# Cross-attention and FP4 FFN in one kernel: Ctx transposed by DMA as two 16-bit planes from the fourth batch on, with new instruction orders

## The chip, the cores and the metric

One Trainium2 chip, one of its cores. The metric is the device time of one execution in microseconds; where several executions were measured, their median stands. The engines are TensorE (PE, with its weight loads PEld), VectorE (DVE), ScalarE (ACT), GpSimd (POOL) and SyncE (SP), which here issues every DMA.

## What is computed

For 16 batches of 256 rows with 512 columns, x and Ctx in fp32:

```
def _L0_xattn_ref(q, k, v):            # q = layernorm(x), k = v = Ctx
    scaled = jnp.einsum('bsd,bse->bde', q, k) * scale
    attn = jax.nn.softmax(scaled, axis=1)
    out = jnp.einsum('bde,bse->bsd', attn, v)
...
    gate_up = jnp.einsum('bsh,oh->bso', x, w_gu)      # FP4 weights, scales per group of 128
    gate, up = (gate_up[..., :I], gate_up[..., I:])   # I = 1408
    h = jax.nn.silu(gate) * up
    y = jnp.einsum('bsi,hi->bsh', h, w_down)
    rms = jnp.sqrt(jnp.mean(y * y, axis=-1, keepdims=True) + EPS)
    return y / rms
x = x + _L0_xattn_ref(_layernorm(x, axis=-1), ctx_2048, ctx_2048)
x = x + _L0_ffn_ref(_layernorm(x, axis=-1), ...)
```

The attention runs over the feature dimension: scores are 512 x 512 per batch, summed over the batch's 256 rows, and the output needs Ctx with its 512 features on the partitions, that is Ctx transposed.

## The kernel before, in words

**Tiling.** A batch is (a, b), with a the macro batch (0 to 7) and b its half (0 or 1); its number is q = 2a + b. A batch has J = 2 row tiles of 128 rows, a macro batch RT = 4 (512 rows). The 512 features are G = 4 groups of 128, the 1408 hidden ones T = 11 tiles of 128. An fp32 product is made in three passes from operands split into a high and a low part (`three_passes`, lines 359 to 361), the gate-up product in two fp16 passes (lines 429 and 430).

**Attention of a batch.** LayerNorm (VectorE `ln1`, `normalise1`; ScalarE `var_1`, `xn_high`; GpSimd `rstd_1`, `xn_low`); Ctx is split by `ctx_high` (ScalarE, line 1386) and `ctx_low` (GpSimd, line 1779); `scores(a, b, e)` makes 128 x 512 scores in psA with six passes, for e = 0 to 3; `maximum`, `exponent` (ScalarE, an Exp and a copy exp_hi) and `exp_low` turn them into weights. `turn_ctx(a, b, pair)` (PE, line 395) transposes four 128 x 128 fp32 blocks of Ctx into psA, two calls a batch; `ctxT_high` (ScalarE, line 1415) and `split_ctxT` (VectorE, line 932) read psA, scale by the inverse sum and write the two parts of ctxT. `mix(a, b, j, e)` is three passes into psA, eight calls a batch; `residual` adds x. Then `ln2` and `normalise2`, which writes into ctx_sb; `xn2_high` and `xn2_low` make fp16 parts, and SP turns them with transposing DMAs (`turn_xn2`, lines 308 and 311), four of 128 KB a batch, into xT.

**FFN of a macro batch m.** `group_sum(m, t, n)`, n = 0 to 7, makes one 128 x 512 sum of a weight group in one of three PSUM banks psG, in turn; it waits until the sum three before it was scaled. Even n are scaled by ScalarE (`scale_even`, line 1434), odd n by VectorE (`scale_odd`, line 964), into part_a and part_b; GpSimd adds the parts (`add_parts`), ScalarE takes `tanh`, VectorE `silu` and `times_up`, ScalarE and GpSimd split h (`h_high`, `h_low`). `down(m, t, rt)` is three passes into psD. At the end `squares`, `mean_squares` (line 982), `inverse_rms` and `finish` (line 995), and SP stores the macro batch (`store`, line 296), 1 MB.

**Order.** Each engine runs a list of such steps written out by hand: a start (lines 670 to 870 for PE), then `ffn(m, attend, ahead)` for m = 1 to 7. In `ffn(m)` the attention of batch (m+1, 1) and then of (m+2, 0) is threaded between sums and downs, so that of the attention of a macro batch the even half is done two FFNs ahead and the odd half one. Each engine works its list strictly in order, and semaphores join the lists; a step that waits holds up all behind it on its engine. SP's list (lines 324 to 351) holds loads, stores and transposing DMAs, in one queue. In macro batch m it runs: `store(m-1)`, which waits for the fourth `finish`; `next_x(m+1, 1)`, load of x after the residual of batch (m+1, 1); `turn_xn2(m+1, 1)`; `next_ctx(m+1, 1)`; `next_x(m+2, 0)`; `next_ctx(m+2, 0)`; `turn_xn2(m+2, 0)`.

Of the kernel before, what the change touches and what calls it, by code (L numbers as in the profile page):

```python
# [25 lines left out]
U32 = mybir.dt.uint32  # L26
ALU = mybir.AluOpType
# [13 lines left out]
def xattn_ffn_kernel(nc, x, ctx_in, gu_packed, gu_scales, dn_packed, dn_scales, out):  # L41
# [22 lines left out]
    with es:  # L64
# [24 lines left out]
        dn_codes = sb("dn_codes", [P, G * (I // 8), 2], U32)  # L89
        dn_magnitudes = sb("dn_magnitudes", [P, 1, 2, CHUNK_WORDS], U32)  # L90
# [59 lines left out]

        def is_first(m):

            return isinstance(m, int) and m == 0
# [49 lines left out]
        ctx_turned = sem("ctx_turned")  # L203
        ctxT_hi_done = sem("ctxT_hi_done")
# [78 lines left out]
        def _(sp):  # L283
# [71 lines left out]
        def _(pe):  # L355
# [130 lines left out]
            def ffn(m, attend, ahead):  # L486
# [3 lines left out]
                group_sum(m, 0, 2)  # L490
                down(m - 1, 9, 1)
                group_sum(m, 0, 3)
                group_sum(m, 0, 4)
                group_sum(m, 0, 5)
                down(m - 1, 9, 2)
                group_sum(m, 0, 6)
                group_sum(m, 0, 7)
                down(m - 1, 9, 3)
                group_sum(m, 1, 0)
                group_sum(m, 1, 1)  # L500
                group_sum(m, 1, 2)
# [4 lines left out]
                down(m - 1, 10, 2)  # L506
                group_sum(m, 1, 5)
                group_sum(m, 1, 6)
                down(m - 1, 10, 3)
                group_sum(m, 1, 7)  # L510
                group_sum(m, 2, 0)
                if attend:
                    scores(m + 1, 1, 0)
                group_sum(m, 2, 1)
# [7 lines left out]
                group_sum(m, 2, 7)  # L522
                down(m, 0, 0)
                group_sum(m, 3, 0)
                group_sum(m, 3, 1)
                down(m, 0, 1)
                if attend:
                    scores(m + 1, 1, 2)
                group_sum(m, 3, 2)
                group_sum(m, 3, 3)  # L530
                group_sum(m, 3, 4)
                down(m, 0, 2)
                group_sum(m, 3, 5)
                group_sum(m, 3, 6)
                group_sum(m, 3, 7)
                if attend:
                    scores(m + 1, 1, 3)
                down(m, 0, 3)
                down(m, 1, 0)
                group_sum(m, 4, 0)  # L540
                group_sum(m, 4, 1)
                group_sum(m, 4, 2)
                down(m, 1, 1)
                down(m, 1, 2)
                if attend:
                    turn_ctx(m + 1, 1, 0)
                group_sum(m, 4, 3)
                group_sum(m, 4, 4)
                group_sum(m, 4, 5)
                down(m, 1, 3)  # L550
                group_sum(m, 4, 6)
                group_sum(m, 4, 7)
                down(m, 2, 0)
                if attend:
                    turn_ctx(m + 1, 1, 1)
                group_sum(m, 5, 0)
                group_sum(m, 5, 1)
                down(m, 2, 1)
                down(m, 2, 2)
                if attend:  # L560
                    mix(m + 1, 1, 0, 0)
                    mix(m + 1, 1, 0, 1)
                    mix(m + 1, 1, 0, 2)
                group_sum(m, 5, 2)
                group_sum(m, 5, 3)
                group_sum(m, 5, 4)
                if attend:
                    mix(m + 1, 1, 0, 3)
                down(m, 2, 3)
# [3 lines left out]
                if attend:  # L573
                    mix(m + 1, 1, 1, 0)
                down(m, 3, 0)
                if attend:
                    mix(m + 1, 1, 1, 1)
# [3 lines left out]
                if attend:  # L581
                    mix(m + 1, 1, 1, 2)
                down(m, 3, 1)
                if attend:
                    mix(m + 1, 1, 1, 3)
                group_sum(m, 6, 3)
                group_sum(m, 6, 4)
                down(m, 3, 2)
                group_sum(m, 6, 5)
                group_sum(m, 6, 6)  # L590
# [1451 lines left out]
```

## Time and profile before

| What | Value |
|---|---|
| time, median of 3 runs (lowest, highest) | 804.05 us (803.61, 804.10) |
| time of the profiled execution | 803.18 us |
| its span, first to last instruction | 801.4 us |
| mean granted TensorE clock | 0.996 of full speed |
| DMA | 35.41 MB, q1 15.6% of the 16 engines' span |

The span is shown in the profile as busy time of each engine, as waits, as groups of instructions by line, and as a timeline. An engine's busy time is the union of its instructions; matmuls are pipelined and their ends are modelled, so start times say more of PE than ends. "issue" is time in which an engine waited for nothing that the profile shows. SPq is SP's DMA queue.

### The profile page before, as it was taken

To read this page: it belongs to the slowest core of one execution; us is meant where nothing else is said; L and a number is where in the kernel's file an instruction comes from. 1 tells how busy PE (TensorE), PEld (TensorE's weight loads), DVE (VectorE), ACT (ScalarE), POOL (GpSimd) and SP (SyncE) were. 2 spreads that over 40 slices of the span, in tenths; PEclk is the share of its full clock that TensorE was granted. 3 is DMA by queue.
4 is the path that set the end of the run, shared out by engine and by line. 5 is a ranking of instruction groups with operands and counts; after the bars stand their busy time and mean duration, and the time that the engine had idled before them with its cause. 6 is when DMAs were issued, how large, how long until landed. Compare 5 with 4: busy or idle time off the path is not lost.

```text
span 801.4 us, 11360 instructions
## 1 busy us (share of the span) xinstructions
PE 764.9 (95%) x3497; PEld 480.1 (60%) x3497; DVE 605.4 (76%) x989; ACT 529.6 (66%) x1010; POOL 611.6 (76%) x484
## 2 busy tenths in 40 slices
PE   3876999999999999999999999999999999999997
PEld 2653666655666566665666656665666656554554
DVE  5677987788677976879767886779768786767764
ACT  3676775668575875748766685758757486557663
POOL 3768897788767977889777887679778896676565
PEclk9999999999999999999999999999999999999999
DMA  5032011141002210130101410022101201010101
GB/s 160 27 80 52 28 22 58 21 112 53 1 32 75 53 54 27 20 100 22 45 27 23 109 54 0 31 77 52 54 27 20 59 9 46 3 25 4 50 0 54
DMA packets 51334, 35.41 MB, mean 44 GB/s; under 512 B 38462, under 2 KB 38985, under 8 KB 51273
## 3 DMA queue, kind: packets, MB, share of 16 engines
q1 hardware_dynamic: 51273, 34.68, 15.6%
q8 instruction: 28, 0.46, 0.2%
q14 instruction: 33, 0.27, 0.1%
HBM read 17.89 MB, written 8.39 MB: 33 GB/s over the span
## 4 chain that ended last, share of the span: by engine, by line
PE 86%; DVE 5%; ACT 3%; issue 2%; POOL 2%; DMA 1%; SPq 0%; DVEq 0%; ACTq 0%; POOLq 0%
PE psG L429 18%; PE psG L430 17%; PE psD L361 10%; PE psD L359 10%; PE psD L360 10%; PE psA L359 7%; PE psA L361 6%; PE psA L360 6%; PE psA L395 1%; DVE part_a L964 1%; DMA ctx_sb<-in_ctx_dram 1%; DVE h L978 1%; POOL xn_lo L1771 1%; DVE part_b L964 1%; ACT gateupT L1462 1%
## 5 line engine op out<-in xcount | busy, mean ns | idle before, releaser
L1802 POOL TENSOR_TENSOR gate_up<-part_a,part_b 128x512 f32<-128x512 f32 x176 | 245.2, 1393 | 136.0 <-DVE h L972 91.6
L429 PE MATMUL psG<-xT_hi,gateupT 128*128 128x512 f16 x704 | 270.0, 384 | 7.3 <-issue 3.4
L430 PE MATMUL psG<-xT_lo,gateupT 128*128 128x512 f16 x704 | 266.9, 379 | 0.0
L1434 ACT ACTIVATE part_a<-psG,gu_scale 128x512 f32<-128x512 f32 x176 | 120.4, 684 | 97.8 <-PE psG L430 74.2
L359 PE MATMUL psD<-down_hi,h_hi 128*128 128x512 f32 x352 | 177.6, 505 | 0.4 <-POOL h_lo L1807 0.4
L964 DVE SCALAR_TENSOR_TENSOR part_b<-psG,gu_scale,part_b 128x512 f32<-128x512 f32 x176 | 131.2, 746 | 55.3 <-ACT part_b L1434 28.5
L964 DVE SCALAR_TENSOR_TENSOR part_a<-psG,gu_scale,part_a 128x512 f32<-128x512 f32 x176 | 130.9, 744 | 46.8 <-ACT part_a L1434 35.1
L429 PEld LDWEIGHTS psG<-xT_hi,gateupT 128*128 128x128 f16 x704 | 68.2, 97 | 139.6 <-issue 73.1
L1434 ACT ACTIVATE part_b<-psG,gu_scale 128x512 f32<-128x512 f32 x176 | 120.0, 682 | 47.1 <-PE psG L430 46.2
L361 PE MATMUL psD<-down_lo,h_hi 128*128 128x512 f32 x352 | 139.1, 395 | 0.0
L360 PE MATMUL psD<-down_hi,h_lo 128*128 128x512 f32 x352 | 138.1, 392 | 0.0
L1807 POOL TENSOR_TENSOR h_lo<-h,h_hi 128x512 fp32r<-128x512 f32 x88 | 116.1, 1319 | 7.7 <-ACT h_hi L1446 7.5
L430 PEld LDWEIGHTS psG<-xT_lo,gateupT 128*128 128x128 f16 x704 | 69.5, 99 | 44.1
L1785 POOL TENSOR_TENSOR exp_lo<-work,exp_hi 128x512 fp32r<-128x512 f32 x64 | 82.6, 1292 | 8.8 <-ACT exp_hi L1403 8.6
L359 PEld LDWEIGHTS psD<-down_hi,h_hi 128*128 128x128 f32 x352 | 66.6, 189 | 31.2 <-POOL h_lo L1807 1.2
L972 DVE SCALAR_TENSOR_TENSOR h<-tanh_g,gate_up 128x512 f32<-128x512 f32 x88 | 72.9, 829 | 9.0 <-POOL h_lo L1807 4.9
L361 PEld LDWEIGHTS psD<-down_lo,h_hi 128*128 128x128 f32 x352 | 66.1, 188 | 15.4
L360 PEld LDWEIGHTS psD<-down_hi,h_lo 128*128 128x128 f32 x352 | 66.7, 189 | 11.4
L978 DVE TENSOR_TENSOR h<-h,gate_up 128x512 f32<-128x512 f32 x88 | 66.9, 760 | 3.9 <-POOL gate_up L1802 1.4
L1446 ACT ACTIVATE h_hi<-h 128x512 fp32r<-128x512 f32 x88 | 55.1, 626 | 21.3 <-DVE h L978 14.4
L913 DVE TENSOR_REDUCE neg_max<-psA 128x1 f32<-128x512 f32 x58 | 39.8, 686 | 24.2 <-PE psA L361 23.1
L1398 ACT ACTIVATE work<-psA,neg_max 128x512 f32<-128x512 f32 x58 | 39.6, 684 | 27.8 <-DVE neg_max L913 27.6
(98 smaller groups left out, 1153.6 us busy)
## 6 DMA issues: line engine op xcount, KB each, us to landing
x_sb<-in_x_dram SPq DMA_DIRECT2D x16, 512.0 KB, 3.5
ctx_sb<-in_ctx_dram SPq DMA_DIRECT2D x16, 512.0 KB, 3.8
out_dram<-x SPq DMA_DIRECT2D x7, 1024.0 KB, 4.3
out_dram<-x SPq DMA_DIRECT2D x4, 256.0 KB, 2.0
gu_words<-_ffn_gate_up_packed_dram SPq DMA_DIRECT2D x1, 704.0 KB, 7.2
xT_hi<-xn_hi SPq DMA_TRANSPOSE x32, 2.5
xT_lo<-xn_lo SPq DMA_TRANSPOSE x32, 2.5
dn_words<-n_L_ffn_down_packed_dram SPq DMA_DIRECT2D x1, 352.0 KB, 5.2
```

The lines of the kernel that those rows point to most:

```text
L359: nc.tensor.matmul(bank, s_hi, m_hi, start=first, stop=False)
L360: nc.tensor.matmul(bank, s_lo, m_hi, start=False, stop=False)
L361: return nc.tensor.matmul(bank, s_hi, m_lo, start=False, stop=last)
L429: nc.tensor.matmul(sum_bank(m, t, n)[:, :], w, xT_hi[m % 2][:, g, :], start=True, stop=False)
L430: nc.tensor.matmul(sum_bank(m, t, n)[:, :], w, xT_lo[m % 2][:, g, :], start=False, stop=True).then_inc(group_sums, 1)
L964: nc.vector.scalar_tensor_tensor(out=part, in0=sum_bank(m, t, n)[:, :], scalar=gu_scale[:, g, k, t:t + 1], in1=part, op0=ALU.mult, op1=ALU ...
L972: nc.vector.scalar_tensor_tensor(out=h[:, :], in0=tanh_g[:, :], scalar=1.0, in1=gate_up[:, 0, :], op0=ALU.add, op1=ALU.mult).then_inc(silu ...
L978: nc.vector.tensor_tensor(h[:, :], h[:, :], gate_up[:, 1, :], ALU.mult).then_inc(h_done, 1)
L1434: nc.scalar.activation(part, sum_bank(m, t, n)[:, :], ACT.Copy, scale=gu_scale[:, g, k, t:t + 1]).then_inc(even_scaled, 1)
L1785: nc.gpsimd.tensor_tensor(exp_lo[:, e, :], work[:, e % 2, :], exp_hi[:, e, :].bitcast(F32), ALU.subtract).then_inc(exp_lo_done, 1)
L1802: nc.gpsimd.tensor_tensor(gate_up[:, k, :], part_a[:, k, :], part_b[:, k, :], ALU.add).then_inc(gate_up_done, 1)
L1807: nc.gpsimd.tensor_tensor(h_lo[:, t % HBUF, :], h[:, :], h_hi[:, t % HBUF, :].bitcast(F32), ALU.subtract).then_inc(h_lo_done, 1)
```

## The change

Batches with q = 2a + b >= 3 no longer run `turn_ctx` on PE. For each row tile j ScalarE copies the 512 fp32 words of Ctx, seen as 1,024 values of 16 bits, into two planes, one of the low and one of the high halves (`split_planes`). SP transposes both planes of a row tile with one transposing DMA of 256 KB, eight blocks of 128 x 128 (`turn_planes`). When both row tiles have landed, ScalarE puts the halves together again, two feature groups at a time (`join_planes`), in ctx_sb, where the fp32 words of the transposed Ctx then stand; `ctxT_high` and `split_ctxT` read them there instead of in psA. The planes lie where the FP4 codes of the down weights lay, so the first `split_planes` waits until all weights are turned. `turn_planes(m+1, 1)` stands in SP's list between `store(m-1)` and `next_x(m+1, 1)`, and `turn_planes(m+2, 0)` between that and `turn_xn2(m+1, 1)`; `turn_planes(1, 1)` comes ahead of `turn_xn2(1, 0)`.

```diff
         down_lo = sb("down_lo", [P, T, D], F32R)
-        dn_codes = sb("dn_codes", [P, G * (I // 8), 2], U32)
-        dn_magnitudes = sb("dn_magnitudes", [P, 1, 2, CHUNK_WORDS], U32)
+        with ExitStack() as scratch:
+            dn_codes = scratch.enter_context(nc.sbuf_tensor("dn_codes", [P, G * (I // 8), 2], U32))
+            dn_magnitudes = scratch.enter_context(nc.sbuf_tensor("dn_magnitudes", [P, 1, 2, CHUNK_WORDS], U32))
+        ctx_planes = sb("ctx_planes", [P, J, 2, D], U16)
+        planesT = sb("planesT", [P, 2, G, ROWS_PER_BATCH], U16)
+        after_planes = sb("after_planes", [P, G * (I // 8) * 2 + 2 * CHUNK_WORDS - 2 * J * D], U32)
         gu_scale = sb("gu_scale", [P, G, 2, T], F32)
...
+        FIRST_BY_DMA = 3
+
+        def by_dma(a, b):
+
+            return a * 2 + b >= FIRST_BY_DMA
...
+        def joined(b):
+
+            return ctx_sb[b][:, :, :].rearrange("p j d -> p (j d)").rearrange("p (e s) -> p e s", e=G)
...
+            def turn_planes(a, b):
+
+                n = a * 2 + b - FIRST_BY_DMA
+                if later(n):
+                    sp.wait_ge(ctx_joined, n * 2)
+                for j in range(J):
+                    sp.wait_ge(planes_done, n * J + j + 1)
+                    sp.dma_start_transpose(planesT[:, :, :, j * P:(j + 1) * P].rearrange("p h e s -> p (h e) s"),
+                                           ctx_planes[:, j, :, :].rearrange("p h d -> p (h d)")).then_inc(planesT_landed, 16)
...
             for a, b in ((0, 0), (0, 1), (1, 0)):
                 next_x(a, b)
+                if (a, b) == (1, 0):
+                    turn_planes(1, 1)
                 turn_xn2(a, b)
                 next_ctx(a, b)
             for m in range(MACROS):
                 if m > 0:
                     store(m - 1)
                 if m + 1 < MACROS:
+                    if m > 0:
+                        turn_planes(m + 1, 1)
                     next_x(m + 1, 1)
+                    if m + 2 < MACROS:
+                        turn_planes(m + 2, 0)
                     turn_xn2(m + 1, 1)
                     next_ctx(m + 1, 1)
                 if m + 2 < MACROS:
...
             def split_ctxT(a, b, pair):
 
                 q = a * 2 + b
-                dve.wait_ge(ctx_turned, q * 2 + pair + 1)
+                if not by_dma(a, b):
+                    dve.wait_ge(ctx_turned, q * 2 + pair + 1)
...
                     e = 2 * pair + k
-                    nc.vector.scalar_tensor_tensor(out=ctxT_lo[:, e, :], in0=bank(a, b, pair)[:, k * 256:(k + 1) * 256],
+                    turned = joined(b)[:, e, :] if by_dma(a, b) else bank(a, b, pair)[:, k * 256:(k + 1) * 256]
+                    nc.vector.scalar_tensor_tensor(out=ctxT_lo[:, e, :], in0=turned,
                                                    scalar=inv_sum[:, e:e + 1], in1=ctxT_hi[:, e, :].bitcast(F32),
                                                    op0=ALU.mult, op1=ALU.subtract).then_inc(ctxT_lo_done, 1)
...
+            def split_planes(a, b, j):
+
+                n = a * 2 + b - FIRST_BY_DMA
+                act.wait_ge(ctx_loaded[b], a * 16 + 16)
+                if n == 0:
+                    act.wait_ge(weights_turned, 3 * T)
+                else:
+                    act.wait_ge(planesT_landed, n * J * 16)
+                words = ctx_sb[b][:, j, :].bitcast(U16).rearrange("p (d h) -> p h d", h=2)
+                nc.scalar.activation(ctx_planes[:, j, :, :], words, ACT.Copy).then_inc(planes_done, 1)
+
+            def join_planes(a, b, pair):
+
+                q = a * 2 + b
+                n = q - FIRST_BY_DMA
+                act.wait_ge(planesT_landed, (n + 1) * J * 16)
+                act.wait_ge(ctx_lo_done, q * J + J)
+                words = joined(b)[:, 2 * pair:2 * pair + 2, :].bitcast(U16).rearrange("p e (s h) -> p h e s", h=2)
+                nc.scalar.activation(words, planesT[:, :, 2 * pair:2 * pair + 2, :],
+                                     ACT.Copy).then_inc(ctx_joined, 1)
...
             def ctxT_high(a, b, pair):
 
                 q = a * 2 + b
-                act.wait_ge(ctx_turned, q * 2 + pair + 1)
+                if by_dma(a, b):
+                    act.wait_ge(ctx_joined, (q - FIRST_BY_DMA) * 2 + pair + 1)
+                else:
+                    act.wait_ge(ctx_turned, q * 2 + pair + 1)
                 if pair == 0:
                     act.wait_ge(inv_sum_done, q + 1)
                     if later(q * J):
                         act.wait_ge(mix_done, q * J)
                 for k in range(2):
                     e = 2 * pair + k
-                    nc.scalar.activation(ctxT_hi[:, e, :], bank(a, b, pair)[:, k * 256:(k + 1) * 256], ACT.Copy,
+                    turned = joined(b)[:, e, :] if by_dma(a, b) else bank(a, b, pair)[:, k * 256:(k + 1) * 256]
+                    nc.scalar.activation(ctxT_hi[:, e, :], turned, ACT.Copy,
                                          scale=inv_sum[:, e:e + 1]).then_inc(ctxT_hi_done, 1)
```

The lists of all four engines are written anew, with the same steps but for those named; the diffs of these lists are left out here. The stretches of the new `ffn` that matter, in which (t, n) is a sum or its scaling and d(t, rt) is a down:

```
PE     (2,6) (2,7) (3,0) d(0,0) d(0,1) scores(m+1,1,2) (3,1) (3,2) d(0,2) (3,3) (3,4) (3,5) d(0,3) d(1,0) (3,6) (3,7)
       (4,0) d(1,1) scores(m+1,1,3) (4,1) (4,2) (4,3) d(1,2) (4,4) (4,5) d(1,3) d(2,0) (4,6) (4,7) d(2,1) d(2,2)
       (5,0) (5,1) (5,2) d(2,3) mix(m+1,1,0,0) mix(m+1,1,0,1) (5,3)
       ...
       (6,6) d(3,3) (6,7) scores(m+2,0,1) (7,0) (7,1) d(4,0) d(4,1) (7,2) (7,3) (7,4) scores(m+2,0,2) d(4,2)
       (7,5) (7,6) (7,7) d(4,3) scores(m+2,0,3) (8,0) (8,1)
ScalarE (3,0) split_planes(m+1,1,1) h_high(1) (3,2) tanh(2) (3,4) exponent(m+1,1,2) (3,6) (4,0) tanh(3) h_high(2)
       join_planes(m+1,1,0) (4,2) exponent(m+1,1,3) (4,4) join_planes(m+1,1,1) (4,6) ctxT_high(m+1,1,0)
       ctxT_high(m+1,1,1) ctx_high(m+2,0,0) (5,0)
       ...
       (6,6) split_planes(m+2,0,1) (7,0) exponent(m+2,0,1) h_high(5) tanh(6) (7,2) (7,4) join_planes(m+2,0,0)
       exponent(m+2,0,2) (7,6) join_planes(m+2,0,1)
VectorE (2,7) finish(m-1,2) times_up(1) finish(m-1,3) (3,1)
```

At the start PE's new list turns the scales after the first `turn_ctx`, turns the weights' first part only after `turn_ctx(0, 1, 1)`, and has `scores(1, 0, 2)` ahead of `group_sum(0, 0, 0)`, while before the change it came after the first three sums.

## Rows read from the trace of the kernel before

**Rows 1.** The page, busy times: engine, us (share of the span) xinstructions.

```profile
PE 764.9 (95%) x3497; PEld 480.1 (60%) x3497; DVE 605.4 (76%) x989; ACT 529.6 (66%) x1010; POOL 611.6 (76%) x484
```

**Rows 2.** PE's timeline, 296.5 to 298.2 us: start, us, engine, line, operation.

```profile
296.54 0.38 PE L429 MATMUL psG<-xT_hi,gateupT 128*128 128x512 f16 x1
296.76 0.38 PE L430 MATMUL psG<-xT_lo,gateupT 128*128 128x512 f16 x1
...
297.66 0.60 PE L395 MATMUL psA<-ident,ctx_sb 128*128 128x128 f32 x4
298.09 0.38 PE L429 MATMUL psG<-xT_hi,gateupT 128*128 128x512 f16 x1
```

**Rows 3.** Chain that ended last, in order of time: start, us, what.

```profile
63.23 3.40 issue
...
275.29 0.72 DVE mean_sq L982
...
368.78 0.72 DVE mean_sq L982
```

**Rows 4.** Cut by stage, one macro batch: busy us (x), PEclk, DMA share, GB/s.

```profile
277.10:370.60 93.50, 93.35 (x422) 58.91 (x420) 72.89 (x118) 63.45 (x123) 75.52 (x59) 1.00 0.16 46
```

**Rows 5.** Waits of PE, whole run: us in total, times, longest us.

```profile
PE psG L395 <- ACT work L1398: 3.6, 3, 1.3
...
PE psG L429 <- DVE part_a L964: 1.9, 8, 0.6
...
PE psA L395 <- DVE ctxT_lo L932: 0.8, 1, 0.8
```

**Rows 6.** Groups by line, PE: shapes xcount | busy us, mean ns | idle before.

```profile
L395 PE MATMUL psA<-ident,ctx_sb 128*128 128x128 f32 x116 | 17.4, 272 | 0.8 <-DVE ctxT_lo L932 0.8
```

**Rows 7.** Groups by line, ScalarE, same columns.

```profile
L1434 ACT ACTIVATE part_a<-psG,gu_scale 128x512 f32<-128x512 f32 x176 | 120.4, 684 | 97.8 <-PE psG L430 74.2 <-POOL gate_up L1802 22.9
...
L1415 ACT ACTIVATE ctxT_hi<-psA,inv_sum 128x256 fp32r<-128x256 f32 x58 | 24.2, 469 | 9.6 <-PE psA L395 9.6
...
L1386 ACT ACTIVATE ctx_hi<-ctx_sb 128x512 fp32r<-128x512 f32 x32 | 19.7, 627 | 5.8 <-DMA ctx_sb<-in_ctx_dram 4.1 <-PE psA L361 1.7
```

**Rows 8.** ScalarE's timeline, 268 to 280 us.

```profile
268.29 0.62 ACT L1365 ACTIVATE xn_hi<-work 128x512 fp32r<-128x512 f32 x1
268.81 0.68 ACT L1434 ACTIVATE part_a<-psG,gu_scale 128x512 f32<-128x512 f32 x1
...
277.96 0.68 ACT L1398 ACTIVATE work<-psA,neg_max 128x512 f32<-128x512 f32 x1
...
279.30 0.67 ACT L1434 ACTIVATE part_a<-psG,gu_scale 128x512 f32<-128x512 f32 x1
```

**Rows 9.** Line 308, the transposing DMAs of xT_hi.

```profile
DMA to landing us min/median/max: 2.4/2.5/4.3
```

**Rows 10.** Timeline of SP's queue, 312 to 361 us.

```profile
312.77 0.37 SPq L285 DMA_DIRECT2D x_sb<-in_x_dram  x1
332.29 1.19 SPq L308 DMA_TRANSPOSE xT_hi<-xn_hi  x1
...
357.86 1.27 SPq L311 DMA_TRANSPOSE xT_lo<-xn_lo  x1
359.17 1.26 SPq L308 DMA_TRANSPOSE xT_hi<-xn_hi  x1
```

**Rows 11.** DMA from 332 to 335 us: busy tenths in 40 slices.

```profile
DMA  0000000000000000000179999998310000000900
```

**Rows 12.** The page, DMA issues: KB each, median us to landing.

```profile
out_dram<-x SPq DMA_DIRECT2D x7, 1024.0 KB, 4.3
```

**Rows 13.** Groups by line, VectorE, same columns as rows 6.

```profile
L978 DVE TENSOR_TENSOR h<-h,gate_up 128x512 f32<-128x512 f32 x88 | 66.9, 760 | 3.9 <-POOL gate_up L1802 1.4
...
L932 DVE SCALAR_TENSOR_TENSOR ctxT_lo<-psA,inv_sum,ctxT_hi 128x256 fp32r<-128x256 f32 x58 | 25.3, 478 | 10.6 <-ACT ctxT_hi L1415 10.6
```

More of the change, by code:

```diff
@@ L701, in _ @@
             mix(0, 1, 1, 3)
+            turn_weights(2)
+            scores(1, 0, 0)
             turn_weights(3)
-            scores(1, 0, 0)
             scores(1, 0, 1)
+            scores(1, 0, 2)
             group_sum(0, 0, 0)
@@ L707, in _ @@
             group_sum(0, 0, 2)
-            scores(1, 0, 2)
             group_sum(0, 0, 3)
@@ L745, in _ @@
+            group_sum(0, 3, 2)
+            group_sum(0, 3, 3)
+            turn_weights(5)
+            scores(1, 1, 0)
+            group_sum(0, 3, 4)
+            group_sum(0, 3, 5)
+            group_sum(0, 3, 6)
+            scores(1, 1, 1)
+            group_sum(0, 3, 7)
+            group_sum(0, 4, 0)
+            group_sum(0, 4, 1)
             down(0, 0, 0)
             down(0, 0, 1)
-            group_sum(0, 3, 2)
+            group_sum(0, 4, 2)
             down(0, 0, 2)
-            scores(1, 1, 0)
@@ L1166, in ffn @@
                 if ahead:
+                    split_ctxT(m + 2, 0, 0)
                     split_ctxT(m + 2, 0, 1)
@@ L1180, in ffn @@
                     ln2(m + 2, 0)
+                times_up(m, 9)
+                if ahead:
                     normalise2(m + 2, 0, 0)
@@ L1475, in ffn @@
                     ctx_high(m + 1, 1, 0)
+                    split_planes(m + 1, 1, 0)
                 scale_even(m, 0, 0)
+                scale_even(m, 0, 2)
                 if attend:
+                    ctx_high(m + 1, 1, 1)
                     var_1(m + 1, 1)
-                scale_even(m, 0, 2)
                 scale_even(m, 0, 4)
@@ L1506, in ffn @@
                 scale_even(m, 2, 6)
+                if ahead:
+                    var_1(m + 2, 0)
                 if attend:
@@ L1509, in ffn @@
                 scale_even(m, 3, 0)
+                if attend:
+                    split_planes(m + 1, 1, 1)
                 h_high(m, 1)
                 scale_even(m, 3, 2)
+                tanh(m, 2)
                 scale_even(m, 3, 4)
@@ L1514, in ffn @@
                     exponent(m + 1, 1, 2)
-                tanh(m, 2)
                 scale_even(m, 3, 6)
+                scale_even(m, 4, 0)
+                tanh(m, 3)
+                h_high(m, 2)
+                if attend:
+                    join_planes(m + 1, 1, 0)
+                scale_even(m, 4, 2)
+                if attend:
+                    exponent(m + 1, 1, 3)
+                scale_even(m, 4, 4)
+                if attend:
+                    join_planes(m + 1, 1, 1)
+                scale_even(m, 4, 6)
+                if attend:
+                    ctxT_high(m + 1, 1, 0)
+                    ctxT_high(m + 1, 1, 1)
                 if ahead:
                     ctx_high(m + 2, 0, 0)
-                if attend:
-                    exponent(m + 1, 1, 3)
-                scale_even(m, 4, 0)
-                h_high(m, 2)
-                scale_even(m, 4, 2)
-                tanh(m, 3)
-                if attend:
-                    ctxT_high(m + 1, 1, 0)
-                scale_even(m, 4, 4)
-                scale_even(m, 4, 6)
-                if attend:
-                    ctxT_high(m + 1, 1, 1)
-                tanh(m, 4)
                 scale_even(m, 5, 0)
@@ L1536, in ffn @@
                 scale_even(m, 5, 2)
+                tanh(m, 4)
+                if ahead:
+                    ctx_high(m + 2, 0, 1)
                 scale_even(m, 5, 4)
@@ L1545, in ffn @@
                 tanh(m, 5)
+                if attend:
+                    var_2(m + 1, 1)
                 scale_even(m, 6, 4)
+                if ahead:
+                    exponent(m + 2, 0, 0)
                 scale_even(m, 6, 6)
                 if ahead:
-                    exponent(m + 2, 0, 0)
-                tanh(m, 6)
-                h_high(m, 5)
+                    split_planes(m + 2, 0, 1)
                 scale_even(m, 7, 0)
@@ L1554, in ffn @@
                     exponent(m + 2, 0, 1)
-                if attend:
-                    var_2(m + 1, 1)
+                h_high(m, 5)
+                tanh(m, 6)
                 scale_even(m, 7, 2)
@@ L1581, in ffn @@
                     ctxT_high(m + 2, 0, 1)
+                tanh(m, 8)
                 scale_even(m, 9, 4)
```

708 lines of the change are left out of this document (344 added, 364 removed).

## The prediction

> **What bounds the kernel now.** I read the page's busy times first: TensorE (PE) is busy 764.9 of 801.4 us [rows 1]. Busy time alone proves little here, because a matmul is booked at 0.38 us or more while the next starts 0.22 us later [rows 2], so I went on to the chain of waits in order of time. There VectorE's mean_sq comes back at 275.29 and 368.78, 93.5 us apart [rows 3]: that is one macro batch of 512 rows. The cut by stage of such a stretch has PE busy 93.35 of 93.50 us at granted clock 1.00, the 2.4 GHz level; VectorE has 72.9 us of work in it, ScalarE 63.5, GpSimd 75.5 [rows 4]. I chose the middle one of five alike. In the list of waits PE's are few and short: 3.6 us for ScalarE's exponents [rows 5], and 3.4 us of issue at 63.2 us, before the first group sum [rows 3].
>
> To see what a stretch is made of I took start times from PE's timeline [rows 2]. Two passes of a group sum start at 296.54 and 296.76: 0.22 us a pass, 0.43 a sum. After the pass at 296.76 a down block of three passes runs until 297.66: 0.90, less 0.22, so 0.23 us an fp32 pass, 0.69 a block. Four transposes of Ctx start at 297.66 and the next matmul at 298.09: 0.43 us for four, 0.108 each (not the 0.27 us that each is booked with). By the order a macro batch has 88 sums (37.8 us), 44 downs (30.4 us), 96 attention passes (22.1 us) and 16 transposes (1.7 us): 92.0 us of 93.5. PE is the bound, and some 1.5 us per macro batch is anything but its own work. That is the view to remember: the start times, not the busy share, say that a microsecond taken from PE is a microsecond off the span.
>
> **The change, part by part.**
>
> Removed from PE: batches 3 to 15 no longer transpose Ctx there, 13 batches x 8 = 104 of 16 x 8 = 128 fp32 transposes (the trace has 116 of them in psA, the rest in psG) [rows 6]. At 0.108 us this is 11.2 us, all of it on the path that sets the end, as nothing else ran on PE meanwhile. Booked time would give 104 x 0.15 = 15.6 us (17.4 us for 116 [rows 6]), which counts an overlap with the next matmul; I take the start-to-start time. These transposes waited once for VectorE's ctxT_lo, 0.8 us [rows 5]; I count 0 for it.
>
> Added to ScalarE: two split_planes and two join_planes a batch, 52 ACTIVATEs over 1,024 two-byte elements per partition, with a 4-byte step on one side. No such row exists. Nearest: 627 ns for 512 fp32 elements out of SBUF, and the slope from 469 ns (256 elements) to 684 ns (512), 215 ns per 256 [rows 7]. 627 + 430 gives 1.06 us, which I take. Below, 0.63 us if the bytes counted and not the elements; above, 2.1 us if every strided two-byte access cost double. The Trainium skill, ScalarE: Activation LUTs (What ACT_TABLE_LOAD costs), has an ACTIVATE with immediate scale at 186 ns plus 0.833 ns an element, thus an estimated 1.04 us; the slope of the rows, 0.84 ns an element, agrees. Back to back, operations start about 0.1 us closer than they last (268.29 to 268.81 for one of 0.62 us) [rows 8], so one plane delays its successors by 0.95 us. Eight per macro batch bring ScalarE from 63.5 to 72.0 us of some 92, 78%: below GpSimd. In sum hidden.
>
> Is it hidden where it stands? A scale_even that comes late keeps one of three psG banks, and PE needs the bank three sums later. In the new order the tightest stretch lies between group sums (m,4,0) and (m,5,3), with both joins of the odd batch. Pitches on ScalarE [rows 7, 8]: scale 0.58 (0.68 less 0.1), tanh or h_high 0.52, exponent with its exp_hi 1.34 (277.96 to 279.30), half a ctxT 0.37 (0.47 less the overlap). Scale (4,2) is done at 0.58 + 0.52 + 0.52 + 0.95 + 0.58 = 3.15 us after sum (4,0) ended; PE asks for its bank after two downs, one scores and four sums, 4.49 us: 1.3 us to spare. Scale (5,0), with both joins ahead of it, has 9.2 us of ScalarE's work before its end, against 11.9 on PE (seven downs, a scores, two mixes, ten sums): 2.7 us to spare for two planes. So at 0.95 us nothing is lost; harm begins where a plane delays by about 2.25 us, and the whole saving of 0.86 us a batch is gone from about 2.7 us (two planes at 0.4 us over 2.3).
>
> Added to SP's queue: 26 transposing DMAs of 256 KB. Present ones move 128 KB, hold SP 1.2 us and land after 2.5 us (2.4 to 4.3) [rows 9, 10]; their packets keep the DMA engines busy for 14 slices of 0.075 us, 1.05 us [rows 11]; the next is issued 1.3 us behind (357.86, 359.17) [rows 10]. Hence 2.5 + 1.3 = 3.8 us for one of twice the size; ends 2.5 (size is free) and 8.6 us (twice the longest). Two of them hold SP for 5 us. For the even batch turn_planes stands between load x at 312.77 and the first transpose of xn2 at 332.29, 19.5 us in which SP does nothing [rows 10]; xn2's turn is not late. For the odd batch it stands between the store and load x.
>
> Added waits: join_planes waits for both landings, and scale_even is queued behind it. **Even batch:** the second split ends 1.5 us after sum (6,6), the join may start 0.6 us after sum (7,4). PE takes six sums, three downs and a scores between these sums, 6.05 us, so the gap is 5.1 us for a landing of 3.8 (the first row tile's planes went out before). Past that there are 1.8 us before exponent 2 holds up scores 3. Cost 0. **Odd batch:** both DMAs stand behind the store, and the store behind VectorE's last finish. Counted from the end of sum (3,0): that finish comes fourth of VectorE operations of about 0.75 us [rows 13], begun 0.4 us before, so at 2.7; the store holds SP to 3.1 and lands after 4.3 us [rows 12], at 7.0. The planes' DMAs are issued at 3.1 and 5.6; the second would land at 9.4 alone, but if their packets queue behind the store's it is 7.0 + 2 x 2.1 = 11.2 and a little for the signal: 11.4. If each also needed its whole 3.8 us: 14.6. The join may start at 9.9 (eight sums, five downs and a scores, 8.3, then 1.6 on ScalarE), and 1.3 us more are to spare: 11.2. Of 9.4, 11.4 and 14.6 I take 11.4, as one DMA ring serves in order: 0.2 us lost, 7 odd batches, **1.4 us**; ends 0 and 7 x 3.4 = 23.8. In macro batch 0 no store stands ahead, but the gap is some 3.5 us, so there one stall of tenths is possible.
>
> Moved data: ctxT_high and split_ctxT read SBUF, not PSUM. ScalarE and VectorE take 0.47 and 0.48 us for 256 columns now [rows 7, 13]. A VectorE product with both inputs in SBUF takes 0.76 us for 512 columns, so half the columns stay between 0.38 and 0.76; I take 0.48. At the upper end 8 of them add 2.2 us to VectorE's 72.9 per macro batch: hidden by PE either way. psA is freed from the transposes, which no wait asks for.
>
> The new orders: downs, sums and scores are the same in number, so PE's sum does not change. They can only touch the 1.5 us per macro batch and the start, where 3.4 us before the first group sum [rows 3] and 3.6 us before the transposes [rows 5] lie open. The new start puts scores 2 of batch 2 ahead of the first sum and delays the weights' turning; I can price neither, and take 0 with ends -4 and +2 us.
>
> **Sum:** the profiled execution took 803.18 us around a span of 801.4; 803.2 - 11.2 + 1.4 = 793.4. The median of the runs is 804.05, 0.9 above it, so 794.2; I say 794.0.
>
> **Rivals.**
>
> 1. Everything is covered and the start gets better: no stall, and the 3.4 us wait is filled. 792.8 - 4 = 788.8. For it, the new order there; against it, that this wait is for a chain of landings, not for an order. Chance 0.10.
>
> 2. Half is given back. ScalarE, VectorE and GpSimd keep their work while PE's shrinks, and a few sums already wait for part_a (1.9 us in 8 waits of the whole run) [rows 5]. If every batch lost 0.43 us to late scales, 5.6 of 11.2 us would come back: 798.4. Against it: ScalarE stands idle for 30 of 93.5 us, the others for 18 and more [rows 4]. Chance 0.14.
>
> 3. All is given back at the odd batches: the second planes' DMA lands at 12.8, halfway between 11.4 and 14.6. 7 x 1.6 = 11.2 us: 804. Planes that delay by 2.7 us each, beyond both bounds, would do the same. Chance 0.06.
>
> 4. Slower: the transposing DMAs need their whole time one after the other, behind the store. At 14.6 the odd batches lose 7 x 3.4 = 23.8 us, less 11.2: 12.6 us slower, 816.7. It decides from 12.8 on, that is where a DMA of 256 KB takes over 2.9 us behind another. For it: 256 KB stand in no row. Against it: four blocks keep the DMA engines 1.05 us [rows 11], eight would 2.1. Chance 0.08. The Trainium skill, VectorE: DVE Perf Modes (Rules for kernel authors), says to transpose 128x128 on TensorE if a result in PSUM is acceptable, as here it is; its table of the three paths has 1309 ns a block by DMA, an estimated 10.5 us for eight in a row, so the odd batches would lose 7 x (7.0 + 21.0 - 11.2) us and the time would be some 910 us. The trace disagrees: four blocks in 2.5 us [rows 9].
>
> That the change does not do what it says is excluded for the count: only 24 transposes stay in PE's order.
>
> **How the numbers follow.** Forecast (794.0, own range 791 to 796.5): 0.62. With rivals 1 and 2 faster has 0.86. A measurement of this kernel tells a difference from none at about 0.2% (1.6 us). Same 0.06 is rival 3, slower 0.08 rival 4. The range takes in rival 1 with a rest for the start, and rival 2 with half of the way to rival 3: 787.5 to 801.0; it leaves out rivals 3 and 4 and a little at the low end.
>
> **What would show it.** Right: 24 instructions at PE's transpose line; a repeating stretch of 92.0 us instead of 93.5; planes of about 1.06 us, ScalarE near 72 us in a stretch; PE's waits few, with one of some tenths near the odd batch's join. Wrong: a join_planes standing for planesT for over 3 us (rivals 3 and 4), or late scales at every batch, seen as PE waits on part_a or part_b of 0.4 us a batch (rival 2); or a stretch of 91.8 us with no stall at all, in which case the store does not delay the planes.

## Result and the profile after

The changed kernel takes 799.91 us, median of six executions (797.09 to 800.91), against 803.73 us for six of the kernel before (803.49 to 804.10): ratio 0.994, 95% interval 0.992 to 0.9959. It is 3.8 us faster; 10.0 us were forecast. The six do not lie as close together as those of the kernel before: two are at 797.1 and 797.6 us, four at 799.9 to 800.9 us. The profiled one is the fastest, 797.09 us.

Busy times on the page of the changed kernel (against [rows 1]):

```profile
PE 756.7 (95%) x3393; PEld 467.5 (59%) x3393; DVE 617.8 (78%) x989; ACT 579.4 (73%) x1062; POOL 613.4 (77%) x484
```

TensorE (PE) has 104 instructions fewer, ScalarE 52 more and 50 us more to do. The groups by line of the new work, ScalarE's joins and splits (against [rows 7]):

```profile
L1424 ACT ACTIVATE ctx_sb<-planesT 128x1024 uint16<-128x1024 uint16 x26 | 35.5, 1364 | 2.4 <-DMA planesT<-ctx_planes 2.4
L1415 ACT ACTIVATE ctx_planes<-ctx_sb 128x1024 uint16<-128x1024 uint16 x26 | 27.2, 1046 | 0.0
```

Line 324, the transposing DMAs of the planes, 26 of them (against [rows 9]):

```profile
DMA to landing us min/median/max: 3.0/4.3/7.1
```

The cut by stage, one macro batch from mean_sq to mean_sq (against [rows 4], same columns):

```profile
460.40:552.50 92.10, 91.61 (x406) 56.87 (x405) 74.58 (x118) 71.15 (x130) 75.59 (x59) 1.00 0.25 58
```

It takes 92.1 us in place of 93.5, at the full clock, with ScalarE at 71.2 us where 72 was expected. So the repeating part does about what was reckoned. What does not is shown by where mean_sq stands. The line of mean_sq has the starts of the first and of the last of seven; first the kernel before:

```profile
L982 DVE TENSOR_SCALAR mean_sq<-sq_sum x7: 158/732/871, 181.6 to 731.4; 128x4 f32<-128x4 f32 x7
```

then the changed kernel:

```profile
L1002 DVE TENSOR_SCALAR mean_sq<-sq_sum x7: 158/375/1098, 183.3 to 725.7; 128x4 f32<-128x4 f32 x7
```

The first mean_sq should come 1.7 us earlier, as by then batches 3 and 4 have lost 16 transposes, and it comes 1.7 us later: 3.4 us are lost in the start even in this execution, the shortest. From first to last it is 542.4 us in place of 549.8, 7.4 us gained; what follows the last takes 69.3 us in place of 70.0.

PE's waits in the changed kernel (against [rows 5]):

```profile
PE psA L393 <- POOL xn_lo L1835: 12.2, 1, 12.2
...
PE psA L393 <- DVE ctxT_lo L952: 2.6, 1, 2.6
```

The second is longer than before (0.8 us there): it stands at 23.9 to 26.4 us, where the kernel before had PE turn the first weights. And ScalarE waits for planesT, 2.4 us in three waits.

Between the first and the last mean_sq PE waits for one thing more than before. The kernel before (182 to 732 us), then the changed one (184 to 726 us):

```profile
PE psG L429 <- DVE part_a L964: 0.6, 4, 0.2
```

```profile
PE psG L463 <- DVE part_a L984: 3.0, 6, 0.5
```

These are late scales of VectorE, 0.5 us once in each stretch.

### The profile page after: what moved, and what is told of

It reads as the page before. It is cut to its first block, busy times and chain, and to the rows that moved or that the text cites. A ratio compares the mean times of both kernels' runs of the same rounds, so it can differ in the third digit from the quotient of the medians.

```text
span 795.0 us, 11268 instructions
## 1 busy us (share of the span) xinstructions
PE 756.7 (95%) x3393; PEld 467.5 (59%) x3393; DVE 617.8 (78%) x989; ACT 579.4 (73%) x1062; POOL 613.4 (77%) x484
## 4 chain that ended last, share of the span: by engine, by line
PE 80%; DVE 9%; ACT 4%; issue 3%; DMA 2%; SPq 1%; POOL 1%; ACTq 0%; DVEq 0%
PE psG L463 17%; PE psG L464 16%; PE psD L395 9%; PE psD L393 9%; PE psD L394 9%; PE psA L393 6%; PE psA L395 6%; PE psA L394 6%; DMA planesT<-ctx_planes 1%; DVE bn L902 1%; DVE part_a L984 1%; DVE part_b L984 1%; DMA gu_words<-_ffn_gate_up_packed_dram 1%; DVE x L1015 1%; DVE neg_max L931 1%
## 5 line engine op out<-in xcount | busy, mean ns | idle before, releaser
L1871 POOL TENSOR_TENSOR h_lo<-h,h_hi 128x512 fp32r<-128x512 f32 x88 | 114.5, 1301 | 10.1 <-ACT h_hi L1489 10.0
L1849 POOL TENSOR_TENSOR exp_lo<-work,exp_hi 128x512 fp32r<-128x512 f32 x64 | 85.7, 1340 | 16.7 <-ACT exp_hi L1442 16.6
L464 PEld LDWEIGHTS psG<-xT_lo,gateupT 128*128 128x128 f16 x704 | 69.5, 99 | 44.5
L393 PEld LDWEIGHTS psD<-down_hi,h_hi 128*128 128x128 f32 x352 | 66.6, 189 | 32.4 <-POOL h_lo L1871 1.8
L998 DVE TENSOR_TENSOR h<-h,gate_up 128x512 f32<-128x512 f32 x88 | 80.8, 918 | 3.1 <-POOL gate_up L1866 1.2
L992 DVE SCALAR_TENSOR_TENSOR h<-tanh_g,gate_up 128x512 f32<-128x512 f32 x88 | 70.9, 806 | 3.6 <-POOL h_lo L1871 3.5
L394 PEld LDWEIGHTS psD<-down_hi,h_lo 128*128 128x128 f32 x352 | 66.6, 189 | 11.4
L393 PE MATMUL psA<-xn_hi,ctx_hi 128*128 128x512 f32 x116 | 51.2, 441 | 15.5 <-POOL xn_lo L1835 12.2
L393 PE MATMUL psA<-exp_hi,ctxT_hi 128*128 128x512 f32 x116 | 53.3, 460 | 3.8 <-DVE ctxT_lo L952 2.6
```

Of the source, the lines that this page charges most:

```text
L393: nc.tensor.matmul(bank, s_hi, m_hi, start=first, stop=False)
L394: nc.tensor.matmul(bank, s_lo, m_hi, start=False, stop=False)
L464: nc.tensor.matmul(sum_bank(m, t, n)[:, :], w, xT_lo[m % 2][:, g, :], start=False, stop=True).then_inc(group_sums, 1)
L992: nc.vector.scalar_tensor_tensor(out=h[:, :], in0=tanh_g[:, :], scalar=1.0, in1=gate_up[:, 0, :], op0=ALU.add, op1=ALU.mult).then_inc(silu ...
L998: nc.vector.tensor_tensor(h[:, :], h[:, :], gate_up[:, 1, :], ALU.mult).then_inc(h_done, 1)
L1849: nc.gpsimd.tensor_tensor(exp_lo[:, e, :], work[:, e % 2, :], exp_hi[:, e, :].bitcast(F32), ALU.subtract).then_inc(exp_lo_done, 1)
```

## The experiments

Theory L: the late landing behind the store explains what is missing against the forecast, and the spread too. Rival S: the start does. Times of one set were taken beside the kernel before on the same chip; that took 803.67, 804.05 and 803.78 us in the three sets.

### e1_again: the changed kernel, another execution

No edit.

> The changed kernel as it is, to see another of its executions. Theory L (late landing): its six executions lie between 797.1 and 800.9 us because the second planes' DMA of an odd batch, issued behind the 1 MB store, lands after anything from 3.5 to 6 us, and ScalarE stands in join_planes when it is late. A slower execution then shows more than the 3 waits for planesT (2.4 us) of the profile at hand, and its repeating stretch is above 92.1 us where they occur. Rival S (start): the spread comes from the first 184 us; then the first mean_sq, at 183.3 us there, moves by as much as the time does.

It takes 801.09 us (800.57 to 801.24, five executions), ratio 0.9964 [0.995, 0.9977]. Its profile, mean_sq again:

```profile
L1002 DVE TENSOR_SCALAR mean_sq<-sq_sum x7: 158/379/1117, 187.2 to 729.8; 128x4 f32<-128x4 f32 x7
```

then, of the lines of the tile planesT, the joins' waits (us, times) and the landings:

```profile
  DMA planesT<-ctx_planes: 2.4, 3
...
DMA to landing us min/median/max: 3.0/4.3/7.2
```

The execution is 4.0 us slower than the first, and of the usual kind: so are the five here and four of the six before. In it mean_sq stands 3.9 us later (187.2), and the joins wait exactly as before, three times, 2.4 us. Theory L falls as the cause of the spread. Nor is it the clock: the two short executions of the first six have a mean granted clock of 0.994, the four long ones 0.995 or 0.996. It is all in the start, and GpSimd's timeline from 9 to 17 us shows where. The first execution, of 797.09 us:

```profile
9.46 2.72 POOL L1835 TENSOR_TENSOR xn_lo<-work,xn_hi 128x512 fp32r<-128x512 f32 x2 [1.32 <-ACT xn_hi L1383]
```

and the second, of e1_again:

```profile
9.63 6.47 POOL L1835 TENSOR_TENSOR xn_lo<-work,xn_hi 128x512 fp32r<-128x512 f32 x2 [1.32 <-ACT xn_hi L1383]
```

The same two subtractions take 2.72 us or 6.47 us, and PE's first scores wait for them. Beside them VectorE decodes FP4 words: the new order has decode(0) and decode(1) right behind normalise1(0, 0, 1), while the old one came to the decode at 12.8 us. In VectorE's timeline the first has

```profile
9.23 0.43 DVE L1038 TENSOR_SCALAR gu_raised<-gu_words 128x512 uint32<-128x512 uint32 x1
9.57 1.49 DVE L1040 TENSOR_SCALAR gu_magnitudes<-gu_words 128x512 uint32<-128x512 uint32 x1
10.98 1.48 DVE L1042 TENSOR_SCALAR gu_magnitudes<-gu_words 128x512 uint32<-128x512 uint32 x1
```

and the second

```profile
9.26 0.42 DVE L1038 TENSOR_SCALAR gu_raised<-gu_words 128x512 uint32<-128x512 uint32 x1
9.59 0.42 DVE L1040 TENSOR_SCALAR gu_magnitudes<-gu_words 128x512 uint32<-128x512 uint32 x1
9.93 0.42 DVE L1042 TENSOR_SCALAR gu_magnitudes<-gu_words 128x512 uint32<-128x512 uint32 x1
```

In each execution it is mainly one of the two engines that is held up: where VectorE's operations run in 0.42 us, GpSimd's first subtraction lasts until VectorE's decode has ended, and where GpSimd runs, two of VectorE's take 1.49 us. This is theory C, put to the test in e5 and e9. The Trainium skill, SBUF — State Buffer (Who interferes with whom), has VectorE, in operations that need a second port, share one pair of ports with GpSimd under an exclusive lock, held for the whole instruction by whichever issues first. The two timelines agree with it: in the second GpSimd's first subtraction, begun 0.04 us after an operation of VectorE, stood through a whole row of them.

### e2_planes_first: planes ahead of the store

```diff
             for m in range(MACROS):
+                if m > 0 and m + 1 < MACROS:
+                    turn_planes(m + 1, 1)
                 if m > 0:
                     store(m - 1)
                 if m + 1 < MACROS:
-                    if m > 0:
-                        turn_planes(m + 1, 1)
                     next_x(m + 1, 1)
```

> SP issues the planes of the odd batch ahead of the store instead of behind it; nothing else. Theory L: no join waits for planesT from macro batch 1 on, landings of the odd batches come down to 3.0 to 4.3 us, the time falls to about 796 us (from 799.9) and its spread to that of the kernel before (0.6 us). Rival S: time and spread stay at 800 and 4 us.

It takes 799.11 us (798.98 to 799.43), 2.0 us less than the changed kernel in the same set. Its xn_lo was held up too (PE's first wait 16.1 us), so the two compare. No join waits, and the landings are

```profile
DMA to landing us min/median/max: 3.0/3.1/5.2
```

So a DMA of 256 KB landed in 3.0 us without the store ahead of it, and the store ahead of it cost 2.0 us of time; between the two profiles' mean_sq it is 1.6 us, 0.9 in the second stretch and 0.7 in the last. The 796 us expected counted the start's loss as part of this theory; that was wrong.

### e3_old_start: the old start before the new repeated part

The lists ahead of `for m in range(1, MACROS - 1)` are those of the kernel before on all four engines, and

```diff
-        FIRST_BY_DMA = 3
+        FIRST_BY_DMA = 5
...
-                if (a, b) == (1, 0):
-                    turn_planes(1, 1)
...
-                    if m + 2 < MACROS:
+                    if m > 0 and m + 2 < MACROS:
                         turn_planes(m + 2, 0)
```

> The start of the kernel before (all four engines' lists ahead of the first repeated FFN, with batches 3 and 4 transposed on TensorE again), the changed kernel from there on (first batch by DMA: 5). Rival S: the start costs 4.3 us (first mean_sq at 183.3 us, where 181.6 less 24 transposes, 2.6 us, was to be had), and the old one takes the first mean_sq back to 181.6: 1.7 us gained, 798.2 us. If all that is missing lay in the late landings (theory L alone), the time would be 799.9 + 16 x 0.108 = 801.6 us.

It takes 796.25 us (795.66 to 796.74): 4.8 us faster than the changed kernel, although 16 transposes went back to PE. (The expectation speaks of 24 transposes before the first mean_sq and priced the start at 4.3 us from the execution of 797.09 us; it is 16, and against the usual one of 801 us the start's price is more.) With 1.7 us for those 16 the new start costs 4.8 + 1.7 = 6.5 us. The first mean_sq stands at 182.2 us, against 187.2. The edit takes away two things at once: the new order of the start, and the planes of batches 3 and 4, which fall into it. The chain of the changed kernel that ended last has one of their splits:

```profile
94.52 0.94 ACT ctx_planes L1415
```

### e4_one_dma: planes transposed once only

```diff
             def turn_planes(a, b):
                 n = a * 2 + b - FIRST_BY_DMA
-                if later(n):
-                    sp.wait_ge(ctx_joined, n * 2)
+                if n > 0:
+                    return
...
-                    act.wait_ge(planesT_landed, n * J * 16)
+                    act.wait_ge(planesT_landed, J * 16)
...
-                act.wait_ge(planesT_landed, (n + 1) * J * 16)
+                act.wait_ge(planesT_landed, J * 16)
```

> The planes are transposed by DMA for batch 3 only; later join_planes takes what lies there, so the context of batches 4 to 15 is that of batch 3 in the mix. All work of the engines stays. Theory L: what is left is the change without DMA waits and without the load that 24 DMAs put on the queue: about 796 us, spread under 1 us. If it stays at 800 us the DMAs cost nothing, and the loss is in ScalarE's planes or in the orders.

It takes 799.14 us (798.95 to 799.31): the same as e2_planes_first. So once the planes go ahead of the store, the 24 DMAs after those of batch 3, 6 MB, cost nothing that can be measured; the late landing is their whole price, 2.0 us.

### e5_decode_waits: no decode beside xn_lo

```diff
             normalise1(0, 0, 0)
             normalise1(0, 0, 1)
+            dve.wait_ge(xn_lo_done, J)
             decode(0)
             decode(1)
```

> The changed kernel, with VectorE waiting for GpSimd's two xn_lo before it decodes the first gate and up weights. Theory C (VectorE's decode of the FP4 words and GpSimd's xn_lo hold each other up): both xn_lo take 2.7 to 3.1 us together in every execution instead of 6.5 in most, PE's first scores start at 12.3 us instead of 16.1, the time is 797 to 797.5 us (from 801.1) and the spread under 1 us. Rival: the decode is needed early, the wait moves the delay of 3 us to the weights, and the time stays at 800 to 801 us.

It takes 797.93 us (797.77 to 798.62), some 3 us less than e1_again, in another set. Behind the start this is the changed kernel, waits for planesT included (three, 2.4 us). GpSimd's timeline:

```profile
9.51 2.48 POOL L1836 TENSOR_TENSOR xn_lo<-work,xn_hi 128x512 fp32r<-128x512 f32 x2 [1.32 <-ACT xn_hi L1384]
```

and mean_sq:

```profile
L1002 DVE TENSOR_SCALAR mean_sq<-sq_sum x7: 158/378/1104, 184.5 to 727.0; 128x4 f32<-128x4 f32 x7
```

The first mean_sq is at 184.5, 2.7 us ahead of e1_again's; the spread is 0.9 us. The decode itself could wait: the delay did not move to the weights, as the rival had it. The contention's price is 2.7 us here and 3.9 us between the two executions without the edit. That the 1.2 us between them come from VectorE's further steps, which the wait delays too, is not shown.

### e6_old_start_pf: both remedies for what e2 and e3 found

The edits of e2_planes_first and e3_old_start together.

> The start of the kernel before and the planes of the odd batch ahead of the store, both together. If start and late landings add up: 796.25 - 2.0 = 794.3 us, repeating stretch 92.1 us throughout, no wait for planesT. Rival: the old start leaves less of the landings' cost (one stretch of 93.0 us in the run without this edit), so only 0.9 us are to be had: 795.3 us.

It takes 795.00 us (794.74 to 799.15; five of six under 796.0, and the sixth had the lowest mean granted clock, 0.986 against 0.992 to 0.996), ratio to the kernel before 0.9901 [0.9882, 0.992]: the fastest version, 9.0 us ahead of the kernel before. There is no wait for planesT, and the first four stretches from mean_sq to mean_sq are 92.1 us each. Against 796.25 it gains 1.25, nearer to the rival's 795.3 than to 794.3, but times of two sets are compared here.

### e7_before_1of4: the transposes alone

The added lines, in the kernel before:

```diff
                 for k in range(2):
                     for j in range(J):
                         e = 2 * pair + k
+                        if q >= 3 and (k, j) != (0, 0):
+                            continue
```

> The kernel before, in which each call of turn_ctx from batch 3 on makes one of its four transposes only, so that three quarters of the transposed context are what lay in psA: 78 transposes fewer, no planes, no DMA, the orders as they were. By the start-to-start price of 0.108 us: 8.4 us less, 795.3 us, and a repeating stretch of 92.2 us. By the booked price of 0.15 us: 11.7 us, 792.0. If TensorE were not the bound: under half of that.

It takes 796.05 us (795.45 to 796.38), 8.0 us less than the kernel before for 78 transposes: 0.103 us each, the start-to-start price and not the booked one. The group of PE's transposes into psA is down from 116 to 38:

```profile
L397 PE MATMUL psA<-ident,ctx_sb 128*128 128x128 f32 x38 | 8.9, 273 | 0.8 <-DVE ctxT_lo L934 0.8
```

So PE was the bound and a transpose was worth what its row says.

### e8_join_plain: the write with a 4-byte step

```diff
-                words = joined(b)[:, 2 * pair:2 * pair + 2, :].bitcast(U16).rearrange("p e (s h) -> p h e s", h=2)
-                nc.scalar.activation(words, planesT[:, :, 2 * pair:2 * pair + 2, :],
+                words = joined(b)[:, 2 * pair:2 * pair + 2, :].bitcast(U16).rearrange("p e (h s) -> p h e s", h=2)
+                nc.scalar.activation(words, planesT[:, 1:2, 2 * pair:2 * pair + 2, :].broadcast_to([P, 2, 2, ROWS_PER_BATCH]),
```

> The changed kernel, in which join_planes writes the high halves side by side, step 2 bytes, and does not put low and high halves together (the context in the mix is not Ctx). It tells the cost of the 4-byte step on writes: join_planes 1.36 us there, 1.05 us here as split_planes is. If this cost lies on the way to the end, 2 x 0.31 us a batch, up to 8 us in all, come back: 793 us. If it is hidden: 801 us with the same repeating stretch of 92.1 us and at most the late landing's 1 to 2 us less.

The lines of the tile planesT, the joins' duration as min, median and max first:

```profile
L1424 ACT ACTIVATE ctx_sb<-planesT x26: 1041/1047/1058, 108.6 to 668.7; 128x1024 uint16<-128x1024 uint16 x26
```

It is 1.05 us in place of 1.36: the 4-byte step costs 0.31 us on writes and nothing on reads (split_planes 1.05 us with the step, 1.05 for this join without). The time alone, 798.03 us (796.38 to 800.06), is inconclusive: its executions lie in two groups, three at 796.4 to 796.8 and three at 799.3 to 800.1, as if by the two ways of xn_lo, of which the profile, one of the long ones, shows one. Between mean_sq and mean_sq of its profile stand 92.1 us in the first, third and fourth stretch, as with the dearer join; the second, with the late landing, is 92.6 in place of 93.0. The dearer join is hidden except at a late landing.

### e9_early_decode: the contention put into the kernel before

```diff
             normalise1(0, 0, 1)
+            decode(0)
             mix_orders()
             first_ctx_low(0, 1)
             gate_up_scales()
             ln1(0, 1)
-            decode(0)
```

> The kernel before with one step moved: VectorE decodes the first weights right after normalise1(0, 0, 1) instead of four steps later, beside GpSimd's two xn_lo. Theory C: the same contention appears here, without any planes: either the two xn_lo take 4.7 us or more together instead of 3.1, and PE's first scores and the whole time are later by that, 1.5 to 2 us (805.5 to 806), or VectorE's decode operations stretch from 0.4 to about 1.5 us. Rival: what stretched xn_lo belongs to the changed kernel's memory layout or loads; then xn_lo takes 3.1 us and the time stays at 804.

It takes 805.95 us (805.59 to 810.46), 2.2 us slower than the kernel before, ratio 1.0033 [1.0018, 1.0049]. VectorE's timeline in the profiled execution:

```profile
9.09 0.43 DVE L1018 TENSOR_SCALAR gu_raised<-gu_words 128x512 uint32<-128x512 uint32 x1 [0.28 <-DMA gu_words<-_ffn_gate_up_packed_dram]
9.43 1.49 DVE L1020 TENSOR_SCALAR gu_magnitudes<-gu_words 128x512 uint32<-128x512 uint32 x1
10.84 1.48 DVE L1022 TENSOR_SCALAR gu_magnitudes<-gu_words 128x512 uint32<-128x512 uint32 x1
```

The contention is in the old kernel as soon as the decode stands there, here in the form that VectorE is held up. It needs neither planes nor their memory. The form in which GpSimd is held up was not seen in it.

The 2.2 us are no clean price of the contention. The decode now also stands ahead of gu_scale_mixed, which PE's first work waits for: 10.7 us in the kernel before, here

```profile
PE psD L448 <- DVE gu_scale_mixed L1003: 13.9, 1, 13.9
```

Of these 3.2 us only 0.9 are left where the first group sum starts (67.5 us against 66.6). Then PE runs at the low level of its clock from 60.5 to 70.7 us, where the kernel before has the full one, and is 2.4 us late at the ninth sum (74.4 against 72.0):

```profile
60.50:70.70 10.20, 6.54 (x16) 0.50 0.42 103
```

The one execution at 810.46 us has the lowest mean granted clock of the seven, 0.987 against 0.990 to 0.995; the clock is a nearer guess for it than GpSimd.

### e10_new_start_mended: the new start with both small edits

The edits of e2_planes_first and e5_decode_waits together.

> The changed kernel with both small edits: VectorE waits for xn_lo before the decode, and the odd batch's planes go ahead of the store. If the two costs add up: 797.9 - 2.0 = 795.9 us with a spread under 1 us; what then remains to the forecast without stall, 792.8 us, is the new start's order. If it stays at 797.9, the late landing costs nothing once the start is mended.

It takes 796.48 us (796.06 to 796.89), ratio 0.9911 [0.9897, 0.9924]. The mean_sq instructions:

```profile
L1002 DVE TENSOR_SCALAR mean_sq<-sq_sum x7: 159/376/1097, 184.2 to 725.2; 128x4 f32<-128x4 f32 x7
```

From 184.2 to 725.2 it is 541.0 us against 549.8 before: 8.8 us for the 88 transposes of batches 5 to 15, where 88 x 0.108 is 9.5. PE's waits for VectorE's scales, 3.0 us here as in the changed kernel, may be what is missing; no run took them away. Against the old start with as many late landings removed (e6: first mean_sq at 182.9) the start is 1.3 us later and has 1.7 us less of transposes: 3.0 us that the new order, with the planes of batches 3 and 4, costs by itself. Against e3 (182.2) it is 3.7 us.

The clock has a part in this difference. The stretch from 15 to 75 us has PE's busy time, the clock, the DMA share and GB/s. In the kernel before:

```profile
15.00:75.00 60.00, 45.35 (x259) 0.97 0.20 53
```

In the changed one:

```profile
15.00:75.00 60.00, 47.23 (x263) 0.94 0.20 53
```

In e6:

```profile
15.00:75.00 60.00, 46.95 (x256) 0.94 0.19 53
```

In e10:

```profile
15.00:75.00 60.00, 46.23 (x259) 0.94 0.20 53
```

That is about 3.5 us at half the clock in the kernel before, and e3 has the same 0.97, but twice that in the others: by these rows an estimated 1.7 us at most. As e6 has the old start and as much of the low clock as the new, the 3.0 us are largely free of it.

## Why the prediction was right or wrong

**PE as the bound, 11.2 us for 104 transposes: right.** e7 has 0.103 us for each, e10 8.8 of 9.5 us in the repeating part. The gain was made, and then largely given back elsewhere.

**Planes on ScalarE: split right, join too low, both hidden.** 1.05 and 1.36 us against 1.06; e8 shows that the difference is the step on the write, and that the repeating stretch does not feel it.

**DMAs and the late landing at the odd batch: the mechanism was right, the sum in part by luck.** Forecast was a second landing 8.7 us after the store goes out (11.4 less 2.7), and 7 times 0.2 us lost. In the profile of the changed kernel SP's queue has the store, and the chain of waits in order of time the second DMA behind it:

```profile
284.23 0.38 SPq L314 DMA_DIRECT2D out_dram<-x  x1
```

and

```profile
286.75 5.96 DMA planesT<-ctx_planes
```

It landed 8.5 us after the store went out. It was not the same for every odd batch: two joins waited 1.0 and 1.2 us, one 0.2 us, four not at all, and only six of the seven have a store ahead. The price was 2.0 us (e2, e4) with the usual start and 1.2 to 1.5 with the mended one (e5 against e10, of two sets). Without the store a DMA of this size landed in 3.0 us, not 3.8.

**The new orders: here the prediction failed.** The step reads "I can price neither, and take 0 with ends -4 and +2 us". In the usual execution the first mean_sq stands at 187.2 us; 181.6 less 1.7 for 16 transposes would be 179.9. The start loses 7.3 us (6.5 by e3), far beyond the upper end. Between 2.7 us (e5) and 3.9 us (the two profiled executions of the changed kernel) of it is the contention of VectorE and GpSimd, for which I had no rival at all, though the lists put the decode beside xn_lo and could have been asked. Some 3 us are the order of the start together with the planes of batches 3 and 4 (e10 against e6). Why they cost that stays open: PE waits 2.6 us for ctxT_lo where it turned weights before, and turns them later; a split of batch 3 stands on the chain; and more of the start runs at the low clock. No experiment moved one of these alone.

**The rivals.** Rival 2 said that half would be given back, and named late scales as the way: 798.4 us. The time is near that, but mainly for another reason. Late scales there were, 0.5 us once in a macro batch and not 0.43 us in every batch, and the repeating part still gained 8.8 us of 9.5. Rival 1 expected the start to get better: its wait of 3.4 us before the first group sum is gone (0.2 us are left), but the start as a whole had the other sign. Rivals 3 and 4 did not come: 2.0 us of late landing, not 11. (Halfway between 11.4 and 14.6 is 13.0 us, not the 12.8 of rival 3.) That 799.9 us lies in the range of 787.5 to 801.0 is luck: the range reached so far up for late scales and late landings, not for the start.

**The sum as it came out:** 803.7 - 11.2 + 2.0 (landing) + 6.5 (start, e3) = 801.0; measured 801.1 in the usual execution (e1), and about 4 us less in those in which GpSimd goes first. As the 6.5 us are taken from e1 and e3, what this tests is e3 itself: 803.7 - 9.5 + 2.0 = 796.2, measured 796.25.

## What to carry to other kernels

When the steps of a list are reordered, the count of work says nothing of the start: lay the new neighbours side by side and ask of each VectorE operation on SBUF what GpSimd does at that moment. Put a transfer whose landing is awaited ahead of a large store in the same queue, where the store can wait, as it could here (e2). And an edit that saves time on the bound engine should be measured with the old order around it first. Before a difference of 1 or 2 us in a start is given to an order, look at the granted clock there. Here the best version, 795.0 us, is the old start with the new repeated part and the planes ahead of the store.

## What the runs showed of the hardware

- Two 128x512 subtractions on GpSimd took 2.5 to 3.1 us, or 6.5 us when VectorE's uint32 decode operations came in between; VectorE's tensor_scalar took 0.42 or 1.49 us. Which engine lost changed from one execution to the next of the same program, and with it the time by 4 us.
- ScalarE moves 1,024 two-byte elements in 1.05 us also when it reads every second one; writing every second one takes 1.36 us.
- A transposing DMA of 256 KB (eight blocks of 128x128, two bytes) landed in 3.0 us, one of 128 KB in 2.5 us; behind a store of 1 MB the one of 256 KB took up to 7.2 us.
- The same program, or one with the same start, had different stretches at the low level of TensorE's clock in its first 75 us: mean 0.97 in e3 and 0.94 in e6. PE went from the first to the ninth group sum in 5.4 us at the full clock (66.6 to 72.0 us in the kernel before) and in 7.0 us where 3.4 us of them were at the low level (e6, 65.7 to 72.7, clock 0.50 from 66.1 to 69.5).
